# Unread bf16 products at nine of TensorE's waits in an eight-layer fp32 kernel

**Profiler page.** The page is one execution under the profiler, slowest core; times in us unless marked ns, Lnnn a source line. Parts: engine busy times, 40 slices in busy tenths (PEclk is TensorE's granted clock), DMA queues, the critical chain, the costliest instruction groups (busy, mean ns, idle before and its releaser), DMA issues.

```text
span 707.9 us, 9896 instructions
## 1 busy us (share of the span) xinstructions
PE 603.9 (85%) x3300; PEld 438.5 (62%) x3313; DVE 511.2 (72%) x880; ACT 333.3 (47%) x524; POOL 296.4 (42%) x258
## 2 busy tenths in 40 slices
PE   5988987998588999999999999994798746599776
PEld 3556765554367888888888888873455422477453
DVE  6997768898694656666565756567789788964795
ACT  3754354777343343343333343331576528443683
POOL 4001323223233656666656666543133346510163
PEclk9998999999799999999999999997899979899996
DMA  8810004400205333334333243003000000000001
GB/s 285 302 62 30 1 1 147 179 1 1 91 0 179 126 126 105 126 126 145 124 116 126 104 146 132 33 1 89 1 1 1 1 2 0 1 1 0 1 15 46
DMA packets 26791, 52.62 MB, mean 74 GB/s; under 512 B 3218, under 2 KB 15588, under 8 KB 26372
## 3 DMA queue, kind: packets, MB, share of 16 engines
q1 hardware_dynamic: 26756, 52.17, 21.3%
HBM read 49.40 MB, written 2.76 MB: 74 GB/s over the span
## 4 chain that ended last, share of the span: by engine, by line
PE 59%; DVE 16%; ACT 7%; issue 4%; POOL 3%; ACTq 0%; DVEq 0%; POOLq 0%
PE ps L1951 25%; PE ps L1960 12%; PE ps L1855 3%; PE ps L1819 2%; PE ps L1876 2%; DVE EX L1333 2%; DVE MX L1330 2%; DVE LN L1168 2%; PE ps L1806 2%; ACT EX L932 1%; PE ps L1717 1%; PE ps L2067 1%; DVE T L1657 1%; PE ps L2057 1%; PE ps L2086 1%
## 5 line engine op out<-in xcount | busy, mean ns | idle before, releaser
L710 POOL TENSOR_TENSOR HE<-HE,CE 128x512 f32<-128x512 f32 x64 | 103.5, 1617 | 102.8 <-DVE HE L1444 96.3
L956 ACT ACTIVATE SGE<-ps 128x512 f32<-128x512 f32 x68 | 40.7, 598 | 154.7 <-PE ps L1951 154.7
L1444 DVE TENSOR_TENSOR HE<-SGE,ps 128x512 f32<-128x512 f32 x68 | 46.4, 682 | 84.7 <-ACT SGE L956 84.6
L1951 PE MATMUL ps<-LH,WH 128*128 128x512 f32 x272 | 84.5, 392 | 2.7 <-DVE HE L1444 2.7
L1951 PE MATMUL ps<-LL,WH 128*128 128x512 f32 x272 | 84.5, 392 | 0.0
L1951 PE MATMUL ps<-LH,WL 128*128 128x512 f32 x272 | 84.2, 391 | 0.0
L1450 DVE TENSOR_TENSOR HLE<-HE,HHE 128x512 fp32r<-128x512 f32 x64 | 50.9, 795 | 16.7 <-ACT HHE L963 16.7
L1951 PEld LDWEIGHTS ps<-LH,WH 128*128 128x128 f32 x272 | 51.1, 189 | 14.0 <-issue 3.4
L1951 PEld LDWEIGHTS ps<-LH,WL 128*128 128x128 f32 x272 | 51.5, 189 | 10.8
L1951 PEld LDWEIGHTS ps<-LL,WH 128*128 128x128 f32 x272 | 51.5, 189 | 10.7
L713 POOL TENSOR_TENSOR WL<-RAWE,WH 128x768 fp32r<-128x768 f32 x30 | 56.8, 1895 | 0.0
(11 more groups left out here) (317 smaller groups left out, 1299.0 us busy)
## 6 DMA issues: line engine op xcount, KB each, us to landing
CE<-comb SPq DMA_DIRECT2D x32, 512.0 KB, 3.9
RAWE<-in_moe SPq DMA_DIRECT2D x34, 384.0 KB, 4.3
W2F<-in_w SPq DMA_DIRECT2D x1, 3072.0 KB, 12.3
W2S<-in_w SPq DMA_DIRECT2D x8, 384.0 KB, 4.5
RAWGU<-in_wgu SPq DMA_DIRECT2D x1, 1408.0 KB, 6.4
X<-in_x SPq DMA_DIRECT2D x2, 512.0 KB, 4.0
CTXT<-in_ctxT SPq DMA_DIRECT2D x1, 1024.0 KB, 5.1
CTX<-in_ctx SPq DMA_DIRECT2D x1, 1024.0 KB, 8.3
```

The source lines that it names most:

```text
L710: nc.gpsimd.tensor_tensor(HE[:, g], HE[:, g], CE[:, slot, g * NB:(g + 1) * NB], ALU.mult).then_inc(ce_done, 1)
L956: nc.scalar.activation(SGE[:, q], ps[:, 2 * q, :], ACT.Silu).then_inc(silu_done, 1)
L1444: nc.vector.tensor_tensor(HE[:, q], SGE[:, q], ps[:, 2 * q + 1, :], ALU.mult).then_inc(up_done, 1)
L1951: last = nc.tensor.matmul(ps[:, 2 * q + m, :], w[:, slot, (2 * m + k) * P:(2 * m + k + 1) * P], x[:, k, g * NB:(g + 1) * NB], start=n == 0 ...
```

**Starting point.**

- median of three runs: 713.9 us (711.7 to 714.4)
- profiled execution: 709.78 us, span 707.9 us
- granted TensorE clock, mean: 0.951
- TensorE busy, VectorE busy: 603.9 us (85%), 511.2 us (72%)
- chain that ended last: PE 59%, DVE 16%, ACT 7%, issue 4%, POOL 3%

**Task.**

```python
    x = x + jnp.tanh(g_xattn[0]) * _L0_xattn_ref(8, 128, 256, L0_xattn_time_decay, L0_xattn_time_first, _layernorm(x, axis=-1), ctx_2048)
    x = x + jnp.tanh(g_ffn[0]) * _L0_ffn_ref(_layernorm(x, axis=-1), L0_ffn_wq_gate, L0_ffn_s_gate, L0_ffn_wq_up, L0_ffn_s_up, L0_ffn_wq_down, L0_ffn_s_down)
    x = x + jnp.tanh(g_xattn[1]) * _L1_xattn_ref(_layernorm(x, axis=-1), ctx_2048, ctx_2048)
    x = x + jnp.tanh(g_ffn[1]) * _L1_ffn_ref(_layernorm(x, axis=-1), L1_ffn_gate_weight, L1_ffn_w1, L1_ffn_w2, L1_ffn_w3, L1_ffn_sw1, L1_ffn_sw2, L1_ffn_sw3)
    x = x + jnp.tanh(g_xattn[2]) * _L2_xattn_ref(_layernorm(x, axis=-1), ctx_2048, L2_xattn_wq, L2_xattn_bq, L2_xattn_wkv, L2_xattn_bkv, L2_xattn_wp, L2_xattn_bp)
    x = x + jnp.tanh(g_ffn[2]) * _L2_ffn_ref(_layernorm(x, axis=-1), L2_ffn_w_gate, L2_ffn_w_up, L2_ffn_w_down, L2_ffn_ln_weight)
    x = x + jnp.tanh(g_xattn[3]) * _L3_xattn_ref(_layernorm(x, axis=-1), mask_BxSx4224_bf0, ctx_2048, ctx_2048, L3_xattn_wq, L3_xattn_wk, L3_xattn_wv, L3_xattn_wo)
    x = x + jnp.tanh(g_ffn[3]) * _L3_ffn_ref(_layernorm(x, axis=-1), L3_ffn_w_gate_up, L3_ffn_w_down)
    return x
```

**Patch.** A helper, `keep_busy`, waits for a step of another engine's chain and then multiplies the bf16 identity by the bf16 causal mask, 128 x 512, into a PSUM bank that nobody reads then, twice by default. It is called 54 times (107 products) in front of waits that TensorE has already: on VectorE's updates of X and its moments, GpSimd's reciprocal roots and multiplications, the rows normalized and rounded one by one, the maxima of layer 5. Nothing is taken out, and no other engine's program is edited.

```diff
--- before.py
+++ after.py
@@ -1704,6 +1704,12 @@
 
         @block.tensor
         def _(pe):
+            def keep_busy(bank, producer, count, n=2):
+
+                pe.wait_ge(producer, count)
+                for _ in range(n):
+                    nc.tensor.matmul(ps[:, bank, :], IDENTB[:], CAUSAL[:].rearrange("p a t -> p (a t)"), start=True, stop=True)
+
             def transpose_ln(n, pairs=range(PAIRS), bank=0, source=ln_ready, count=None):
 
                 count = B * n if count is None else count
@@ -1757,6 +1763,10 @@
                 if b % 2:
                     last.then_inc(fold_psum, 1)
             pe.wait_ge(fold_evac, KC * 2)
+            for n in range(2):
+                keep_busy(5, wkv_guess, 2 * n + 2)
+            for n in range(3):
+                keep_busy(5, yT_ready, n + 1)
             for b in range(B):
                 pe.wait_ge(yT_ready, 2 * (KC - 1) + b // PAIRS + 1)
                 if b >= 2:
@@ -1832,6 +1842,10 @@
             pe.wait_ge(wround_ready, 4 + NT3 + 2)
             transpose_weights(GU_GROUPS, GU_GROUPS + 2, 0)
             pe.wait_ge(wT_ready, GU_GROUPS)
+            keep_busy(2, f0_h, 2 * NH0 - 1)
+            keep_busy(2, f0_hi, 2 * NH0 - 1)
+            keep_busy(2, f0_h, 2 * NH0)
+            keep_busy(2, f0_lo, 2 * NH0 - 1, 1)
             down_l0(1)
             transpose_weights(GU_GROUPS + 2, len(WGROUPS), 0)
             pe.wait_ge(wamax_ready, 3)
@@ -1881,6 +1895,8 @@
                         transpose_ln(2, SECOND_HALF, 6)
                     if s == 0 and a == 1:
                         transpose_q(SECOND_HALF)
+                        keep_busy(7, at_keys, 16 * a + 2)
+                        keep_busy(7, at_shift, 16 * a + 1)
                     if s == 2 * B:
 
                         pe.wait_ge(at_exp, 16 * a + s)
@@ -1922,7 +1938,11 @@
 
 
             pe.wait_ge(gw_lo, 1)
+            keep_busy(6, at_out, 2 * B)
             pe.wait_ge(x_new, 3 * B)
+            keep_busy(6, moments_ready, 4 * B - 1)
+            keep_busy(6, moments_ready, 4 * B)
+            keep_busy(6, rstd_ready, 2 * 3 + 2)
             passes = [(x, w, k) for x, w in ((LH, GWH), (LL, GWH), (LH, GWL)) for k in range(KC)]
             transpose_ln(3)
             for g in range(2):
@@ -2003,6 +2023,14 @@
                 last.then_inc(moe_back, 1)
 
 
+            for b in range(B - 2, B):
+                keep_busy(7, x_new, 3 * B + b + 1)
+            keep_busy(7, moments_ready, 5 * B - 1)
+            keep_busy(7, moments_ready, 5 * B)
+            keep_busy(7, rstd_ready, 2 * 4 + 1)
+            for b in range(PAIRS):
+                keep_busy(7, ln_ready, 4 * B + b + 1)
+            keep_busy(7, rounded, 1)
             for b in range(B):
                 if b == PAIRS:
                     transpose_q(FIRST_HALF)
@@ -2041,6 +2069,13 @@
                 last.then_inc(proj_psum, 1)
 
 
+            for b in range(2, B):
+                keep_busy(6, x_new, 4 * B + b + 1)
+            keep_busy(6, moments_ready, 6 * B)
+            keep_busy(6, rstd_ready, 2 * 5 + 1)
+            for b in range(PAIRS):
+                keep_busy(6, ln_ready, 5 * B + b + 1)
+            keep_busy(6, rounded, B + 1)
             transpose_ln(5, FIRST_HALF, 4, rounded, B)
             pe.wait_ge(w2_tern, 3 * B)
             pe.wait_ge(x_new, 5 * B)
@@ -2057,6 +2092,11 @@
                             last = nc.tensor.matmul(ps[:, 2 * j + m, :], QT[:, k, b * P:(b + 1) * P],
                                                     WT2[:, m, k * HID2 + j * NB:k * HID2 + (j + 1) * NB], start=k == 0, stop=k == KC - 1)
                     last.then_inc(f2_psum, 1)
+            for b in range(B - 3, B):
+                keep_busy(6, f2_h, 2 * b + 2)
+                keep_busy(6, f2_amax, b - 1)
+            for b in range(B - 2, B):
+                keep_busy(6, f2_weighted, b + 1)
             for b in range(B + 1):
                 if b < B:
                     pe.wait_ge(f2_rounded, b + 1)
@@ -2136,6 +2176,10 @@
                     last.then_inc(s3_out, 1)
 
 
+            for b in range(B - 2, B):
+                keep_busy(0, x_new, 6 * B + b + 1)
+            for b in range(2):
+                keep_busy(0, rounded, 2 * B + b + 1)
             transpose_ln(7, FIRST_HALF, 2, rounded, 2 * B)
             for b in range(B + 3):
                 if b < B:
@@ -2152,6 +2196,11 @@
                         last.then_inc(done, 1)
                 if b == 1:
                     transpose_ln(7, SECOND_HALF, 6, rounded, 2 * B)
+                if b == B:
+                    keep_busy(0, f3_gate_scaled, B)
+                    keep_busy(2, f3_up_scaled, B)
+                if b == B + 1:
+                    keep_busy(0, f3_h, B)
                 if b >= 3:
                     h = b - 3
                     pe.wait_ge(f3_hT, 2 * (h + 1))
@@ -2166,6 +2215,8 @@
                     last.then_inc(f3_down, 1)
                 if 2 <= b < B + 2:
                     h = b - 2
+                    if h == B - 1:
+                        keep_busy(2, f3_scales, B)
                     pe.wait_ge(f3_rounded, h + 1)
                     if h == 0:
                         pe.wait_ge(x_new, 7 * B)
```

**Forecast.** It took TensorE, partly at half clock after its waits, to bound work at nine places: 713.9 - 12.7 (gain) + 2 (pairs' cost) + 3 (clock not holding) = 706.2 us. It predicted 706 us, between 701 and 711.

**Effect.** New time over old: 0.9959, so close to no change.

The changed kernel takes 708.99 us in the median of 20 runs (704.41 to 711.13), the kernel before 710.35 us in 20 (708.82 to 714.88). The ratio, taken over the executions of both, is 0.9959, with a 95% interval of 0.994 to 0.9977: faster by 0.41%, some 2.9 us (the two medians differ by 1.4), not the 7.9 us of the forecast. The profiled execution is slower than the median of its kind (709.91 us), and its span, 708.0 us, is the same as before's 707.9; what it shows is where gain and loss lie.

A forecast was written before the change was run, and what follows sets the result against it.

The forecast's parts named there:

- nine places: Where TensorE waits for other engines' chains and following work runs partly at half clock; 12.7 us of gain in all.
- the pairs' own cost: Pairs standing behind or at the awaited event, about 0.45 us each; with the others, 2 us in all.
- a clock that would not hold: Pairs about 1 us apart are hardly 0.5 busy, and gaps at some places stay long; 3 us taken off.
- more than 0.5%: Whole kernel faster by over 0.5%, chance 0.82; within 0.5%, 0.13; slower, 0.05.
- The 713.9 us: Time of the kernel before, from which the forecast took off the gain and to which it added the costs.
- five of the nine places: Layer 0, ahead of layers 4 and 5, layer 5's hidden rows, ahead of layer 7: 1.0, 1.6, 1.2, 1.0, 1.0 us gain.
- the down products of layer 1: Second place in the diff's order: work bound by TensorE, 1.6 us of gain.
- the transposes for layer 3: Fourth place in the diff's order: work bound by TensorE, 1.6 us of gain.
- the last batches of layer 7: Ninth place, called plainest: two transposes and two sets of products save some 2.6 us; 2.5 us of gain counted.
- the work that was taken to be bound by TensorE: At the nine places, the part of at most 19 us recoverable at full clock that lies on the path: 12.7 us.
- a pair at 0.45 us: Two unread products before a wait, pipelined, take about 0.45 us; most pairs run inside the wait.
- The start of layer 4's attention: Third place in the diff's order: work bound by TensorE, 1.2 us of gain.

**Why the gain was a third of the forecast.**

The forecast put 12.7 us of gain on nine places, took off 5 us for the pairs' own cost and for a clock that would not hold, and came to 706 us, with 0.82 for more than 0.5%. Measured were 708.99 us against 710.35, ratio 0.9959 (0.994 to 0.9977), about 2.9 us. The direction and the range held; the size did not, and the gain of more than 0.5% that had 0.82 did not come. That the time lies in the range of 701 to 711 us says little: the unchanged kernel lies in it too. The 713.9 us that the gain was taken from is the median of three of its runs, and 20 runs gave 710.35; from there the same sum gives 702.7, so that 706 came within 3 us of the time measured is in part luck.

**The main cause: five of the nine places give almost no time.** These are the back-transposes of layer 0 and the transposes ahead of layers 4 and 5, of layer 5's hidden rows and ahead of layer 7. With pairs (two unread products behind each wait that was put in) at these five alone, 80 products, the kernel took 0.999 of the time before (0.9969 to 1.0011), although its mean clock rose from at most 0.953 to 0.961 and more. With 23 products at the down products of layer 1, the transposes for layer 3 and the last batches of layer 7 alone it took 0.9961 (0.994 to 0.9982), the same as the whole change. The forecast had put 5.8 us on the five; set side by side by the starts of VectorE's instructions, they gave 0.5 us together in the profile of the whole change (-0.3 in layer 0, 0.5 and 0.3 ahead of layers 4 and 5, nothing at the other two). This reading by place carries the point, more than the time of the kernel with the five alone: in that one's profile 2.6 us came at the last batches of layer 7, which have no pair there, and about 4 us went at falls of the clock at 557, 585, 612 and 677 us. The step that failed is the work that was taken to be bound by TensorE: TensorE's share of those stretches was counted, not what ends last behind it. The transposes ahead of layer 5 show it, and those ahead of layers 4 and 7 further below; for the back-transposes of layer 0 and layer 5's hidden rows the starts alone were read, and what ends last there was not followed. In the kernel before (timeline; in brackets the idle time of the engine just before and what ended it):

```profile
577.28 1.97 PE L1717 MATMUL ps<-IDENT,LN 128*128 128x128 f32 x8 [6.95 <-DVE LN L1175]
...
582.45 0.23 DVE L1560 TENSOR_SCALAR USC<-DEQ,NWC 128x4 f32<-128x4 f32 x1
583.01 1.41 DVE L1593 SCALAR_TENSOR_TENSOR H<-ps,USC,S 128x512 f32<-128x512 f32 x2 [0.33 <-ACT S L1033]
```

and after:

```profile
578.87 1.04 PE L1723 MATMUL ps<-IDENT,LN 128*128 128x128 f32 x8
...
583.86 0.23 DVE L1560 TENSOR_SCALAR USC<-DEQ,NWC 128x4 f32<-128x4 f32 x1
...
584.13 1.41 DVE L1593 SCALAR_TENSOR_TENSOR H<-ps,USC,S 128x512 f32<-128x512 f32 x2
```

The eight transposes fell from 1.97 to 1.04 us. But VectorE had 0.33 us of idle time in front of its first product of layer 5, and has none now: it is still normalizing and rounding the second half. All that the faster transposes could give was these 0.3 us.

**The pairs queue.** The forecast priced a pair at 0.45 us and let most run inside the wait. The price held at full clock (the next transposes begin 0.44 us after the last pair of layer 7). TensorE takes them in order, and a pair whose step has long passed still runs. Ahead of layer 4 the clock had fallen before the first of them:

```profile
489.02 7.03 PE L1711 MATMUL ps<-CAUSAL,IDENTB 128*128 128x512 bf16 x20
...
494.49 1.14 DVE L1175 TENSOR_SCALAR LN<-LN,INV 128x256 f32<-128x256 f32 x4
...
495.88 1.04 PE L1723 MATMUL ps<-IDENT,LN 128*128 128x128 f32 x8
```

Twenty products ran in one string for 7.03 us. VectorE's four rounding instructions, of which the transposes await the first two, began at 494.49; the last product began at 495.67, when all four were done, and the transposes started 0.7 us later against VectorE than before. Ahead of layer 7 the updates of X, the step that the first pairs wait for, come after the rounding that the next pairs wait for:

```profile
667.34 1.70 ACT L1070 ACTIVATE LN<-LN,INV 128x256 f32<-128x256 f32 x4 [2.50 <-DVE INV L1624]
...
668.17 1.47 PE L1711 MATMUL ps<-CAUSAL,IDENTB 128*128 128x512 bf16 x6 [1.72 <-DVE X L1642]
...
669.48 1.04 PE L1723 MATMUL ps<-IDENT,LN 128*128 128x128 f32 x8
```

TensorE stood 1.72 us for the update of X; then six products of 1.47 us ran when ScalarE's second rounding, which the transposes await, was just done, and these begin 1.2 us later against the other engines than before. It cost nothing in the end, since ScalarE's next batch is last there; the 1.0 us forecast did not come either. So the tying to steps did not spread the work over the wait; it piled it up at its end.

**What held.** The last batches of layer 7 were forecast at 2.5 us and gave 2.2 (a late pair of 0.45 us, which was foreseen, included), the down products of layer 1 at 1.6 and gave 1.3 to 1.5, the transposes for layer 3 at 1.6 and gave 0.8: the same in all three profiles of kernels with pairs there, while in the five others layer 3's transposes gained nothing. Both other gains were also seen without a pair, in profiles in which the fall was missing: 1.5 us at the down products in a second profile of the kernel before, and the 2.6 us at the last batches with pairs at the five places alone. They come from the clock, then, and pairs are one way to keep it up. The start of layer 4's attention was forecast at 1.2 us; 0.8 was read after, but the same was read with no pair there at all, so it can't be put down to the pairs. In each of the four profiles with this gain a fall near 557 us takes 0.9 to 1.1 back. The waits of that place alone, without products, gave a ratio of 1.0019 (0.9997 to 1.0041).

**Falls elsewhere took part of it back.** The three places gave 4.3 us in the profile of the kernel that has only them, and 2.8 us by the times. In the profile of the whole change 19.5 us less of TensorE's own work lay at half clock, 5.7 us were gained at the places, and 3.8 us lost to falls at 228, 559 and 603 us, in stretches that had run at full clock in the profile before; 1.9 us more went to a DMA that landed late. The forecast had 3 us for a clock that does not hold at the nine places, and nothing for other places. Whether the change brings these falls is not settled. A second profile of the kernel before shows none of the three, but falls come and go there as well: it lacks the one at layer 1's down products. New ones came without any product too, at 557 us with all 54 waits alone and at 64 us with all but two of them. The kernel before's runs spread from 0.953 of the clock and 708.6 us to 0.939 and 714.7.

The Trainium skill, "TensorE: Matmul & The Clock Gate", section "Part 1: The HAM clock gate (the 'warmup' mystery)", says that the clock is set by how busy TensorE has been of late. Ahead of layer 5 the traces agree: 0.33 to 0.43 busy before and a fall, 0.54 to 0.66 with the products and none. At layer 1's down products they show more than that: with the same gap of 2.10 us ahead, the clock fell in one execution of the kernel before and not in another. And what is gained by the clock is decided behind TensorE.

With all 54 waits and no product the ratio was 0.9963 (0.9947 to 0.9979); with the two waits at layer 4's attention alone it was 1.0019, with the other 52 alone 1.0. This was not explained, and by the ratios alone the part of the products in the whole change's gain is therefore less certain than the comparison of the three places with the five. The fastest executions tell them apart: with all the waits and no product they reach 708.61 us, as the kernel before does in the same series (708.62), and with the 80 products at five places 708.68. With the 23 products at three places nine of twelve are below the kernel before's fastest (708.38), down to 703.83. So the waits were followed by fewer long executions, and only the products at these places by shorter ones than the kernel before has.

**What to carry to other kernels.**

Before filling TensorE's waits, look behind each one at the first instruction of the next engine: its idle time in front of it, and what ended that, is the most that a faster TensorE can give. Fill only where TensorE is last until the end of the stage (here three of nine), read the gain from more than one execution, and tie no more products to a wait than fit between the steps, since they run in order and late ones stand in front of the awaited work. The mean clock is no measure of success: 80 products that gained nothing raised it more than 23 that gained.

**What the runs showed that was not expected.**

The clock's falls differ between executions of one program: 0.939 to 0.953 over 31 runs of the kernel before, 0.966 to 0.984 over 20 of the changed one, and the time mostly goes with it (714.7 to 708.6 us, 710.6 to 704.4). A single profile of such a kernel can therefore show a place gained or lost that the change did not touch, as the last batches of layer 7 with no pair there. A store that is read back took 2.0 us from issue to landing in one execution and 3.7 us in another, and the gap that it made in TensorE's work was followed by a fall in the densest stretch of the kernel.
